# Taking the next tile's inner rows out of PSUM ahead of a weight split in two mixture-of-experts stages

### What is the reference?

```python
# first mixture, inner width 512, top 2 of 8
h = silu(xt @ w1) * (xt @ w3)
y = y + g[:, None] * (h @ w2)
# second mixture, inner width 1024, top 2 of 8
h = gelu(x_flat @ w1[e].T + b1[e], approximate=False)
y = h @ w2[e].T + b2[e]
out = out + comb[:, e:e+1] * y
```

### Which lines change?

In DVE's step for a tile the left half of the new expert's first-layer weights is split after `hidden` of the next tile, where it stood in front of it. Everything else stays.

```diff
                     hidden_rest(t, uses, slot)
-                    if nxt := ahead(t, uses, slot, 2):
-                        split_w_in(nxt[0], 2, 0)
                     if nxt := ahead(t, uses, slot, 1):
                         hidden(*nxt)
                     if nxt := ahead(t, uses, slot, 2):
+                        split_w_in(nxt[0], 2, 0)
                         x_rest(*nxt)
                         split_w_in(nxt[0], 2, 1)
```

### What did one profiled run look like?

How to read it: one execution, slowest core, us unless ns; L and a number is a source line. 1 busy time by engine, 2 the same in 40 slices (tenths; PEclk the granted TensorE clock), 3 DMA queues, 4 the chain that set the end, 5 groups by cost and what they waited for, 6 DMA issues and landing times. The chain is left out here.

```text
span 1760.3 us, 36495 instructions
## 1 busy us (share of the span) xinstructions
PE 1548.6 (88%) x9216; PEld 1286.8 (73%) x9216; DVE 1032.4 (59%) x3475; ACT 621.4 (35%) x1399; POOL 823.5 (47%) x1578
## 2 busy tenths in 40 slices
PE   5899999999999993999999918999839999999994
PEld 5788888888888872878887804554438888888894
DVE  5556666666666654555566454666656655666652
ACT  2323333333333331222222241111115556555562
POOL 0032443434444333666677602777745545544551
PEclk9999999999999996999999958999969999999997
DMA  5034433333333411564323367777426532222223
GB/s 187 4 129 171 136 134 134 134 134 134 134 134 134 134 57 54 139 151 71 48 48 51 48 154 186 162 150 158 89 75 157 155 73 36 36 36 36 36 41 91
DMA packets 198905, 183.39 MB, mean 104 GB/s; under 512 B 117851, under 2 KB 187353, under 8 KB 195337
## 3 DMA queue, kind: packets, MB, share of 16 engines
q1 hardware_dynamic: 165192, 123.95, 24.8%
q0 software_dynamic: 25984, 31.06, 10.9%
q10 hardware_dynamic: 7680, 27.84, 4.4%
HBM read 108.41 MB, written 55.65 MB: 93 GB/s over the span
## 5 line engine op out<-in xcount | busy, mean ns | idle before, releaser
L1084 PE MATMUL bank<-ffn_w_in_parts,ffn_x_t 128*128 128x512 f32 x1416 | 363.6, 405 | 1.3 <-DVE ffn_w_in_parts L1217 0.8
L1084 PEld LDWEIGHTS bank<-ffn_w_in_parts,ffn_x_t 128*128 128x128 f32 x1416 | 262.3, 192 | 55.6 <-DVE ffn_w_in_parts L1217 4.2
L1108 PE MATMUL bank<-ffn_w_out_parts,ffn_hidden_t 128*128 128x256 f32 x2124 | 284.5, 288 | 18.4 <-DVE ffn_hidden_t L1207 18.4
L1108 PEld LDWEIGHTS bank<-ffn_w_out_parts,ffn_hidden_t 128*128 128x128 f32 x2124 | 262.7, 191 | 24.1 <-issue 16.1
L826 PE MATMUL bank<-h_t,attn_h_tile 128*128 128x512 f32 (+1 forms) x1092 | 259.3, 387 | 4.0 <-POOL attn_h_tile L663 4.0
L872 PE MATMUL bank<-support,attn_probs_t 128*128 128x512 f32 x650 | 247.1, 413 | 1.3 <-DVE attn_probs_t L721 1.3
L826 PEld LDWEIGHTS bank<-h_t,attn_h_tile 128*128 128x128 f32 x1092 | 193.7, 189 | 42.1 <-issue 4.2
L1048 POOL DMA_INDIRECT x<-ffn_y,ffn_dst x118 | 198.6, 1683 | 51.8 <-issue 49.9
L702 ACT CAST attn_probs_t<-bank 128x512 fp32r<-128x512 f32 (+1 forms) x182 | 98.8, 557 | 329.5 <-PE bank L841 329.4
L721 DVE TENSOR_TENSOR attn_probs_t<-bank,attn_probs_t 128x512 fp32r<-128x512 f32 (+1 forms) x182 | 116.5, 652 | 152.8 <-ACT attn_probs_t L702 152.8
L1401 PE MATMUL bank<-normed_parts,nbr_adj_t 128*128 128x512 f16 x676 | 164.7, 387 | 42.3 <-DVE nbr_adj_t L1511 37.6
(11 more groups left out here) (270 smaller groups left out, 2299.2 us busy)
## 6 DMA issues: line engine op xcount, KB each, us to landing
adj_tile<-in_adj SPq DMA_DIRECT2D x25, 1663.5 KB, 7.0
mask<-attn_mask ACTq DMA_DIRECT2D x26, 832.0 KB, 3.4
w_w_in<-in_w SPq DMA_DIRECT2D x28, 256.0 KB
w_w_in<-in_w_t SPq DMA_DIRECT2D x28, 256.0 KB
w_w_out<-in_w_t SPq DMA_DIRECT2D x28, 256.0 KB
w_w_out<-in_w SPq DMA_DIRECT2D x28, 128.0 KB
x<-attn_x_out SPq DMA_DIRECT2D x26, 128.0 KB, 1.7
xn<-attn_x_normed SPq DMA_DIRECT2D x26, 128.0 KB, 2.0
```

Of the source, the lines that this page charges most:

```text
L1084: ins = pe.matmul(bank[2 + 2 * slot + b][:, :], XT[:, slot, xp, k, :], WIP[:, wp, k, b * CH:(b + 1) * CH], start=n == 0 and k == 0, stop=n ...
L1108: ins = pe.matmul(bank[7][:, 0:D], HTT[:, hp, k, :], WOP[:, wp, k, :], start=n == 0 and k == 0, stop=n == 2 and k == KH - 1)
```

### How long did it take before?

| what | value |
|---|---|
| time, median of 3 runs | 1761.91 us (1760.3 to 1765.34) |
| profiled execution | 1762.09 us, span 1760.3 us |
| PE matmul busy | 1548.6 us (88%) |
| DVE busy | 1032.4 us (59%) |
| ACT busy | 621.4 us (35%) |
| POOL busy | 823.5 us (47%) |

### Did it help?

The kernel needs nearly the same time, 0.33% less.

| | time, median | ratio to before, 95% interval |
|---|---|---|
| before, same series | 1764.14 us (16 runs) | |
| changed kernel | 1757.78 us (16 runs) | 0.9967 [0.9956, 0.9978] |

The change makes the kernel faster by 0.33%, 5.8 us of 1764.14. The profiled execution of the changed kernel has a span of 1758.0 us, against 1760.3 us.

The account below looks back on a forecast made before the run. The prediction took TensorE to bound both experts' stages, with DVE mattering only at the seven expert changes in each. Its sum was 1761.9 - 5.5 (second stage) + 6 (first stage) = 1762.4 us, range 1757 to 1768 us.

Parts of the forecast that it names:

- the second stage's gain of 5.5 us: Second stage: estimated gain for two effects together, the transposes starting earlier at changes and shorter waits for later remainders.
- The first stage loses 4.6 to 7.4 us, say 6: First stage: DVE idles before the inner rows, both splits end later; seven changes at 0.66 to 1.05 us are lost.
- the mean gap of ordinary tiles (0.66 us): First stage: DVE's gap at ordinary tiles, 34.5 / 52 = 0.66 us, taken as the lower loss per change.
- the 0.53 us read as TensorE's wait for the right split: First stage, tile shown: TensorE already waits 0.53 us for the right split, so the delay passes straight to it.
- In the second stage only 0.2 us per change come at once: Second stage, at the change: the next first layer's right half needs the right split; some 0.2 us per change, 1.4 us in all.
- the right split of the new first-layer weights ending at the same moment in either order: Second stage, change compared: the right split ends at 1643.54 in either order; before, the right half started at about 1643.8.
- Earlier transposes shorten a wait one tile later: Second stage: GELU comes forward, DVE reaches later remainders about 0.9 us sooner; can take most of the second layer's 6.1 us wait.

### Why was the prediction wrong?

The prediction was 1762.4 us, no change that matters: 6 us lost in the first stage against 5.5 us won in the second. The change measured 0.33% faster (ratio 0.9956 to 0.9978), 5.8 us. The main cause is the second stage: with the new order there alone the kernel was 13 us faster (9 to 17; 10.6 us between the traces of before and after), while the new order in the first stage alone cost 5.3 us (3 to 7). So the step that failed is the second stage's gain of 5.5 us: about half of what came, with two terms too small and one left out.

- **The first stage loses 4.6 to 7.4 us, say 6: right.** The inner rows can't be taken out before the first layer ends, so DVE idles where the left split used to run, both splits end later, and TensorE waits for them. The first stage's new order alone cost 5.3 us, and TensorE then waited 9.5 us for DVE's x remainder over the seven changes, where before it had waited 4.7 us for the inner rows in the whole stage. With the 0.69 us cast of the left split put back in front of the inner rows the trace's loss in that stage fell from 5.6 to 2.7 us; the kernel's time, 1.4 to 8.3 us above before, is too uncertain to show it. A price per change taken from the mean gap of ordinary tiles (0.66 us) hid that the two tiles of a turn of DVE's loop differ: by the results' intervals a change loses 0.9 to 1.2 us on odd tiles and 0.4 to 0.6 us on even ones. And the 0.53 us read as TensorE's wait for the right split was a weight load's: over the whole stage its matmuls waited 0.8 us in all for right splits, in three waits.
- **In the second stage only 0.2 us per change come at once: too small.** This rested on the right split of the new first-layer weights ending at the same moment in either order. In the change compared it ends 0.44 us sooner, since control work that kept DVE from the left split for 0.37 us now runs under the copy of the inner rows. The interval between DVE's results at a change fell by about 0.5 us (10.36 to 9.89 us).
- **Earlier transposes shorten a wait one tile later: right, but too small.** GELU comes forward, DVE reaches the hidden remainders 1.2 us sooner (0.9 predicted), then the second layer's split and the next remainder, and TensorE's wait for it fell from 1.20 to 0.38 us in the change compared. At changes on even tiles at full clock the next tile won 0.93 us. With the second layer's weight split left out of the second stage, that gain of the new order over the old fell to 0.1 us at most, so it does go by way of that split.
- **Missing from the sum: TensorE's clock.** In the old order TensorE stands still for 1.7 to 2.2 us at every change of the second stage, and behind 14 of 28 of these waits (3, 5, 3 and 3 of 7 in four traces) the granted clock fell, to 0.63 to 0.74 on average over the first layer behind it, whose 12 matmuls then took 4.0 to 4.6 us instead of 3.0 us. The Trainium skill, "TensorE: Matmul & The Clock Gate", section "Part 1: The HAM clock gate (the "warmup" mystery)", says that the array falls back from 2.4 to 1.2 GHz when it is little used, and that the number of slow matmuls at a kernel's start varies between runs of the same kernel. The traces agree with the first, and show a like variation in the middle of a kernel, with 3 to 5 of 7. All 14 are among the 20 changes on even tiles, behind 1.9 to 2.2 us; behind the 1.7 to 1.85 us of the 8 changes on odd tiles the clock never fell. In the new order TensorE's standstill is cut in two, 0.6 to 0.8 us and then 0.2 us with matmuls between them, and none of 21 changes in three traces was followed by a slow first layer. Whether the shorter standstill, the break in it or the transposes, which now run ahead of it and not behind it, keep the clock up is not shown: no run separates them. Nor is the fall certain: at the second stage's last tile TensorE waits 2.36 us in all seven traces, whichever the order, and the clock fell behind that wait in five of them (second layer 4.5 to 4.6 us) and not in two (3.36 us). In the kernel before a slow first layer cost about 0.77 us (7.50 against 6.73 us), because a slower TensorE then waits less for DVE in the next tile (0.4 us instead of 1.2 us); without the second layer's split it cost 1.6 us.

The sum by the traces of before and after for the second stage, 10.6 us: five changes on even tiles at 0.47 + 0.93 us, two on odd tiles at 0.9 us each, three slow first layers at 0.77 us, together 11.1 us, less 0.5 us of small differences the other way. The 5.5 us of the prediction is half of that; the slow clock of this traced execution accounts for 2.3 us of what was missed, the two undersized terms, less the small differences, for the rest.

The 13 us won with the new order in the second stage alone and the 5.3 us lost with it in the first alone leave 7.7 us where the full change measured 5.8 us; the intervals are wide enough for both, and the traces give 10.6 - 5.6 = 5.0 us.

### What carries over to other kernels?

Work put in front of an engine's next read of PSUM is free as long as the engine would have had to wait for that read anyway (here up to 1.1 us at a change of the first stage): compare the end of the earlier work with the end of the matmuls that produce the data, stage by stage, before the two are exchanged. The same exchange can win in one stage and lose in another, and a net of two large terms is worth running apart. When TensorE's wait is shortened or broken up, look also at the clock of the matmuls behind it, and at the next tile.

### What was not expected of the hardware?

- Behind a standstill of 1.9 to 2.2 us at an expert change of the second stage the granted clock fell in 14 of 20 cases, and behind one of 1.7 to 1.85 us in none of 8, though the work at each change is the same; behind the split standstill of 0.6 to 0.8 and 0.2 us it never did (0 of 21). Behind the 2.36 us at the stage's last tile it fell in 5 of 7 traces.
- DVE's control work in front of a conditional block shows as idle time behind a single instruction of 0.69 us (0.24 to 0.38 us in front of the left split or its remainder) and does not show behind the copy of 1.28 us.
